# A decoder kernel on eight cores: wo loaded early, the context strand in seven steps, and products with the identity in PE's waits

## The chip, the cores and the metric

The kernel runs on one Trainium2 chip, on all 8 of its cores, as one launch. Each core computes one of the 8 batch elements and exchanges nothing with the others. The metric is the time of the launch on the device in microseconds, which is that of the slowest core. The engines of a core are called PE (matmul), DVE (vector), ACT (activations), POOL (GpSimd) and SP (which here only issues DMAs). Each runs its own instructions strictly in the order in which they were written, and waits on semaphores for the others.

## The reference

For one batch element `x` is 256 tokens by 128 features, and `ctx` is 256 by 128. Everything is float32. Six blocks follow each other, each with a residual and a layer norm:

```python
x = LN(x + linear_attention(x, Wq, Wk, Wv, Wo))    # 64 heads of 64 within one token: relu(q), relu(k), kv = k^T v, out @ Wo
x = LN(x + cross_attention(x, ctx))                # 16 heads of 8, softmax
x = LN(x + moe_relu(x))                            # 8 experts of 256, top 2
x = LN(x + gated_delta(x))                         # conv, 4 heads, recurrence over 256 tokens
q = elu(x @ Wq.T) + 1;  k = elu(ctx @ Wk.T) + 1;  v = ctx @ Wv.T
x = LN(x + q * ((k*v + cumsum(k*v)) / cumsum(k)))  # the prefix part depends on ctx alone
x = LN(x + moe_silu(x) + shared(x))                # 8 experts of 256, top 2, and one shared of 512
```

The parts on `ctx` alone (keys and values of the cross attention, the ratio of the running sums) depend on nothing that is computed from `x`.

## The kernel before

The 256 tokens are two tiles of 128, t = 0 and 1. The work is written as strands, one per stage and tile, each a generator for each engine that yields a name at the end of each step: F (products of x with Wk, Wq and Wv), G0 and G1 (the per-token attention outputs in five groups, "out"), W0 and W1 (the product with wo, eight slots, then fold and norm), X (everything that depends on ctx alone), C0 and C1 (cross attention and first experts), D (projection, convolution and gates of the delta block), S0 and S1 (its preparation "gm", "decay", "kk", six levels of a triangular inverse, then u, u2, u3, o, state) and T0 and T1 (its output, the prefix block, the second experts).

A table, ORDER, fixes by hand in which order the steps of the strands are written: `F:18 X:1` is 18 steps of F and then one of X. All engines follow the same table, so a step of X between two steps of F puts its PE instructions between those of F on PE and its DVE instructions between those of F on DVE. An engine never passes a waiting instruction.

F begins with 16 products for the keys (L335), which DVE accumulates (L379); then q and v parts alternate (L344), two banks of PSUM each. DVE takes the q parts (L389) and ACT the v parts (L360). In G, DVE divides three of the five groups (L452, L453, L456); two go by a copy of ACT (L437) and a product of POOL (L464) through one staging tile. The product with wo (L478) waits for all groups of its tile.

X has four steps. On PE these are the matmuls for the keys (L546), the values (L551), the prefix part (L555, L556) and a folded weight (L561, L562). On DVE the fourth step, "prefix2", holds all of L596 to L610: a halving of constants, two products, two scans, a reciprocal, two products and the copies of the folded weight. It stands between the second and third group of G0.

DMAs are issued by SP. The weights of q, k and v fill `wqkv_sb` as three areas of 16 KB per partition. wo comes as four chunks of two DMAs of 0.5 MB each (L1515) into the areas of q and v; each chunk waits until F has used that part of both. The first experts' weights (L1518) come into the area of k after the product with wo of tile 0, the second experts' (L1522) later still.

In the delta block PE runs the projections (L911, L912), waits for the convolution on DVE (L1117) and ACT, runs the gate products (L918, L921, L924), then gm (L933), decay (transposes, L940), kk (L952) and the levels (L966, L977, L978). In T0 a transpose called the turn (L536) stands behind each layer norm, L1260 is the query of the prefix block, L1264 its output, L1271 and L1286 the second experts; L986, L994 and L1006 are u, u2 and o of tile 1's strand S1, which run between them.

## Time and profile before

| | |
|---|---|
| three runs | 268.79, 270.04, 270.55 us, median 270.04 |
| the profiled execution | 270.72 us |
| its span, the slowest core (core 2) | 268.0 us |
| spans of the eight cores | 259.0 to 268.0 us |
| mean granted TensorE clock of core 2 | 0.860 |
| PE, PE weight load, DVE, ACT, POOL busy | 207.2, 177.3, 140.0, 73.4, 32.6 us |
| the chain that ended last | PE 56%, DVE 22%, issue 12%, ACT 4% |
| instruction packets for PE (queue q8) | 24, of 16 KB |

The stages of core 2: loading and F until about 55 us, G and W until about 99, cross attention and first experts until about 157, the preparation of the delta block until about 182, its levels until about 206, the tails until 265. A matmul of float32 is two records of PE, each with a weight load. A clock of 1.00 in a row of the profile is 2.4 GHz, 0.50 is 1.2 GHz. "Issue" in the chain or as a releaser is time in which the engine waited for nothing that the profile shows.

### The profile page before, as it was taken

Reading aid. Unit: us, or ns where it says so; the run is one execution under the profiler, and the core shown is the slowest. Engines: PE = TensorE matmul, PEld = TensorE weight load, DVE = VectorE, ACT = ScalarE, POOL = GpSimd, SP = SyncE. Lnnn points to the kernel's source line nnn. Section 1 sums busy time; section 2 is a strip of 40 time slices with the busy share of each in tenths; the row PEclk is TensorE's granted clock in tenths of the full one; section 3 lists DMA queues with packets and bytes.
Section 4 is the critical chain, followed back from the end, with each engine's and each line's share of the span. In section 5 each row is a group of like instructions: output and inputs, shape, how many; then the busy total and the mean of one; then the engine's idle time right before and its main releaser. Section 6 shows DMA issues by size and latency. Waiting matters only on the chain.

```text
span 268.0 us, 7740 instructions; the slowest of 8 cores (259.0 to 268.0 us)
## 1 busy us (share of the span) xinstructions
PE 207.2 (77%) x3004; PEld 177.3 (66%) x3004; DVE 140.0 (52%) x391; ACT 73.4 (27%) x192; POOL 32.6 (12%) x42
## 2 busy tenths in 40 slices
PE   2999999935189898677989837498896778796962
PEld 2888989924189776555979725166795567685851
DVE  3672342342953336173135744757455457777683
ACT  1003323301102000333445405421311034454440
POOL 0000000001233400100000010235302120010000
PEclk9999999995559999795599955758999659999997
DMA  6999998760000350000006800000000000000000
GB/s 152 294 281 323 279 188 170 170 153 10 0 5 2 90 230 4 2 1 2 2 0 216 370 5 0 0 4 1 6 2 2 0 1 2 0 2 2 0 1 20
DMA packets 4995, 20.07 MB, mean 75 GB/s; under 512 B 480, under 2 KB 1376, under 8 KB 4576
## 3 DMA queue, kind: packets, MB, share of 16 engines
q1 hardware_dynamic: 4816, 19.45, 25.2%
q8 instruction: 24, 0.39, 0.6%
q10 hardware_dynamic: 144, 0.13, 0.2%
q14 instruction: 11, 0.09, 0.1%
HBM read 19.45 MB, written 0.13 MB: 73 GB/s over the span
## 4 chain that ended last, share of the span: by engine, by line
PE 56%; DVE 22%; issue 12%; ACT 4%; POOL 2%; DMA 1%; DVEq 1%; POOLq 0%; ACTq 0%
PE front L344 11%; PE front L335 6%; PE front L478 5%; DVE q_sb L1422 3%; PE front L424 2%; DVE q_sb L1428 2%; PE back L697 2%; PE back L715 1%; DMA x_inT<-in_xT 1%; PE front L697 1%; ACT q_sb L1345 1%; PE front L668 1%; PE front L715 1%; PE back L658 1%; PE front L640 1%
## 5 line engine op out<-in xcount | busy, mean ns | idle before, releaser
L344 PE MATMUL front<-x_inT,wqkv_sb 128*64 128x128 f32 x512 | 29.2, 274 | 0.0
L344 PEld LDWEIGHTS front<-x_inT,wqkv_sb 128*64 128x64 f32 x512 | 27.9, 137 | 1.5 <-issue 1.0
L1286 PE MATMUL back<-xT,v_sb 128*128 128x128 f32 x120 | 19.2, 299 | 3.1 <-DVE q_sb L1422 2.6
L389 DVE SCALAR_TENSOR_TENSOR q_sb<-front,ksum 128x1024 f32<-128x1024 f32 x8 | 9.8, 1225 | 20.6 <-PE front L344 20.6
L527 POOL TENSOR_TENSOR mv<-mv,mhalf 128x1 f32<-128x1 f32 x12 | 6.6, 548 | 113.9 <-DVE mv L523 113.9
L1286 PEld LDWEIGHTS back<-xT,v_sb 128*128 128x128 f32 x120 | 16.6, 207 | 4.6 <-issue 4.3
L335 PE MATMUL front<-x_inT,wqkv_sb 128*128 128x256 f32 x64 | 15.7, 411 | 5.0 <-DMA x_inT<-in_xT 5.0
L424 PE MATMUL front<-v_sb,q_sb 64*64 64x66 f32 x360 | 9.0, 264 | 13.5 <-DVE o_sb L456 6.1
L360 ACT ACTIVATE v_sb<-front 128x1024 f32<-128x1024 f32 x8 | 8.4, 1051 | 36.2 <-PE front L344 36.2
L335 PEld LDWEIGHTS front<-x_inT,wqkv_sb 128*128 128x128 f32 x64 | 13.3, 210 | 7.0 <-issue 5.0
L478 PE MATMUL front<-wqkv_sb,o_sb 64*64 64x128 f32 x512 | 17.2, 281 | 0.9 <-DVE o_sb L456 0.5
L424 PEld LDWEIGHTS front<-v_sb,q_sb 64*64 64x64 f32 x360 | 8.3, 176 | 14.4 <-issue 14.4
L478 PEld LDWEIGHTS front<-wqkv_sb,o_sb 64*64 64x64 f32 x512 | 14.9, 138 | 2.5 <-issue 2.2
L464 POOL TENSOR_TENSOR o_sb<-f_h,rnorm 128x896 f32<-128x896 f32 (+1 forms) x4 | 9.8, 2456 | 52.3 <-DVE rnorm L453 52.3
L1345 ACT ACTIVATE q_sb<-back,small_sb 128x128 f32<-128x128 f32 x30 | 9.3, 362 | 15.2 <-DVE q_sb L1428 10.4
L379 DVE SCALAR_TENSOR_TENSOR f_h<-front,f_h 128x512 f32<-128x512 f32 x15 | 10.4, 692 | 3.7 <-DVE f_h L379 2.1
L437 ACT ACTIVATE f_h<-front 128x924 f32<-128x924 f32 (+1 forms) x4 | 3.5, 886 | 29.3 <-PE front L424 22.3
L1304 PE MATMUL front<-v_sb,q_sb 128*128 128x128 f32 x40 | 6.9, 294 | 5.8 <-DVE q_sb L1428 5.3
L1422 DVE SCALAR_TENSOR_TENSOR q_sb<-back,small_sb,q_sb 128x128 f32<-128x128 f32 x30 | 9.1, 345 | 3.8 <-ACT q_sb L1345 3.0
L1224 POOL TENSOR_TENSOR wqkv_sb<-wqkv_sb,small_sb 128x256 f32<-128x256 f32 x12 | 9.6, 821 | 10.2 <-DVE wqkv_sb L1132 6.2
L1304 PEld LDWEIGHTS front<-v_sb,q_sb 128*128 128x128 f32 x40 | 5.2, 190 | 7.5 <-issue 7.3
L1428 DVE SCALAR_TENSOR_TENSOR q_sb<-q_sb 128x256 f32<-128x256 f32 x20 | 8.3, 419 | 0.1
(360 smaller groups left out, 416.7 us busy)
## 6 DMA issues: line engine op xcount, KB each, us to landing
wqkv_sb<-in_w_qkv SPq DMA_DIRECT2D x4, 1024.0 KB, 21.3
wqkv_sb<-in_w_o SPq DMA_DIRECT2D x8, 512.0 KB, 7.2
v_sb<-in_g_w SPq DMA_DIRECT2D x1, 3840.0 KB, 14.3
wqkv_sb<-in_w_qkv SPq DMA_DIRECT2D x8, 256.0 KB, 6.9
wqkv_sb<-in_f_w SPq DMA_DIRECT2D x1, 2048.0 KB, 8.0
small_sb<-in_small SPq DMA_DIRECT2D x1, 1519.0 KB, 21.3
small_sb<-in_small SPq DMA_DIRECT2D x1, 836.0 KB, 11.6
x_inT<-in_xT ACTq DMA_DIRECT2D x1, 128.0 KB, 3.7
```

What stands on the lines that cost most here:

```text
L335: mm = nc.tensor.matmul(fb[m % 4][:, k * S:(k + 1) * S], wqkv_sb[:, 0, (2 * m + k) * P:(2 * m + k + 1) * P], x_inT[:, :], start=True, stop ...
L344: mm = nc.tensor.matmul(double[half * HALF:(half + 1) * HALF, i // 4, (i % 4) * P:(i % 4 + 1) * P], wqkv_sb[:, w, (8 * m + i) * HA:(8 * m ...
L379: ins = nc.vector.scalar_tensor_tensor(acc, bank[:, :], 0.0, acc, ALU.max, ALU.add)
L389: ins = nc.vector.scalar_tensor_tensor(q_sb[:, :, 8 * m:8 * m + 8], double[:, :, :].rearrange("p b (i u) -> p u (b i)", u=P), 0.0, ksum[:, ...
L424: mm = nc.tensor.matmul(double[ch * HALF:(ch + 1) * HALF, h, k * VW:(k + 1) * VW], q_sb[rows, u, :], v_sb[rows, u, :], start=True, stop=True)
L464: nc.gpsimd.tensor_tensor(out_place(t, first, count), slots(stage, count)[:, :, :, 0:HA].rearrange("p h n j -> p j h n"), rnorm[:, t, i % ...
L478: mm = nc.tensor.matmul(double[jh * HALF:(jh + 1) * HALF, ch, 0:D], o_sb[rows, t, jh * (HA // 2) + j, :], wo_sb[rows, jh * (HA // 2) + j, ...
L1286: mm = nc.tensor.matmul(hidden_bank(t, e, w)[:, tile(kf)], g_sb[:, w, a:a + P], xT[:, tile(t)], start=True, stop=True)
L1304: mm = nc.tensor.matmul(bank[2 + place[0]][:, tile(place[1])], hs[:, t, j % 2, kf, :], g_sb[:, 2, a:a + P], start=(kf == 0 and j <= E), st ...
L1345: ins = nc.scalar.activation(h1s[:, t, e % 2, kf, :], hidden_bank(t, e, 0)[:, tile(kf)], ACT.Identity, bias=b1[:, n:n + 1], scale=0.5)
L1422: ins = nc.vector.scalar_tensor_tensor(h1s[:, t, e % 2, kf, :], hidden_bank(t, e, 1)[:, tile(kf)], b3[:, n:n + 1], h1s[:, t, e % 2, kf, :] ...
L1428: nc.vector.scalar_tensor_tensor(hs[:, t, j % 2], hs[:, t, j % 2], 1.0, h1s[:, t, j % 2], ALU.add, ALU.mult).then_inc(tsem["h_ready"][t], 1)
```

## The change

There are four parts.

First, wo comes earlier. Its first two chunks go into the area of k, which is free after the 16 key products; the last two go into the first halves of the q and v areas. The first experts' weights move to the second halves of q and v, still after wo_filled of tile 0. The semaphores of the chunks are others, and `w_pe` reads from two views.

Second, the context strand X has seven steps. On DVE "prefix2" is cut into four: halving and two products; the two scans; the reciprocal; the rest. All steps stand within F.

Third, a strand K is new. It has 18 steps on PE alone, each of three matmuls of the 128x128 identity with itself, into a PSUM bank that nobody reads before it is written again, with no wait and no semaphore: 54 products, 8 steps in the preparation and 10 in the first tail.

Fourth, ORDER is written anew throughout.

```diff
+KEEP_PREP, KEEP_TAIL, KEEP = 8, 10, 3
-    "X": ["keys", "values", "prefix", "prefix2"],
+    "X": ["keys", "values", "prefix", "prefix2", "prefix3", "prefix4", "prefix5"],
+    "K": ["keep"] * (KEEP_PREP + KEEP_TAIL),
...
-    F:18 X:1 F:5 X:1 F:2 X:1 F:8 G0:2 X:1 G0:3 G1:1 W0:1 G1:1 W0:3 G1:2 W0:3 G1:1 W0:2 W1:2 W0:1 W1:1 C0:2 W1:1 C0:1
+    F:18 X:1 F:5 X:2 F:3 X:2 F:2 X:1 F:2 X:1 F:3 G0:5 G1:2 W0:2 G1:1 W0:1 G1:1 W0:2 G1:1 W0:3 W1:2 W0:2 W1:2 C0:1
...
-        wo_sb = wqkv_sb[:, 1:3, :].rearrange("p w (j n) -> p (w j) n", n=P)
-        f_sb = wqkv_sb[:, 0, :].rearrange("p (w n) -> p w n", w=2)
+        wo_early = wqkv_sb[:, 0, :].rearrange("p (w j n) -> p w j n", w=2, n=P)
+        wo_later = wqkv_sb[:, 1:3, 0:HA * HA // 2].rearrange("p w (j n) -> p w j n", n=P)
+        f_sb = wqkv_sb[:, 1:3, HA * HA // 2:]
...
+            yield "prefix2"
             ones = one[:, :].to_broadcast([P, S])
             nc.vector.tensor_tensor_scan(p_kp[:, :], ones, p_t[:, :], 0.0, ALU.mult, ALU.add)
             chain(nc.vector.tensor_tensor_scan(p_ratio[:, :], ones, p_kv[:, :], 0.0, ALU.mult, ALU.add))
+            yield "prefix3"
             nc.vector.reciprocal(p_kp[:, :], p_kp[:, :])
+            yield "prefix4"
...
+        def k_pe(pe):
+            for n in range(KEEP_PREP + KEEP_TAIL):
+                place = fb[0][:, 0:P] if n < KEEP_PREP else bb[1][:, 0:P]
+                for _ in range(KEEP):
+                    nc.tensor.matmul(place, ident, ident, start=True, stop=True)
+                yield "keep"
...
                 for k in range(W_CHUNKS):
-                    last = 2 * (k + 1) - 1
-                    sp.wait_ge(sem["front_filled"], max(uses.index(("q", last)), uses.index(("v", last))) + 1)
+                    if k == 0:
+                        sp.wait_ge(sem["front_filled"], KU)
+                    elif k >= W_CHUNKS // 2:
+                        last = 2 * (k - W_CHUNKS // 2 + 1) - 1
+                        sp.wait_ge(sem["front_filled"], max(uses.index(("q", last)), uses.index(("v", last))) + 1)
```

DVE in the loading stage and the first output groups, before, from the last q parts of F on (`q_sb<-front,ksum`); `rnorm` and `o_sb` are the groups of G0:

```order
L389 SCALAR_TENSOR_TENSOR q_sb<-front,ksum 128x128x8 x4
L452 TENSOR_SCALAR rnorm<-front 128x14
L453 RECIPROCAL rnorm<-rnorm 128x14
L456 TENSOR_TENSOR o_sb<-front,rnorm 128x128x7
L452 TENSOR_SCALAR rnorm<-f_h 128x14
L453 RECIPROCAL rnorm<-rnorm 128x14
L596 TENSOR_SCALAR small_sb<-small_sb 128x78
L598 SCALAR_TENSOR_TENSOR qpad<-back,qpad 128x256
L599 TENSOR_TENSOR qpad<-back,qpad 128x256
L601 SCALAR_TENSOR_TENSOR qpad<-one,qpad 128x256
L602 SCALAR_TENSOR_TENSOR p_ratio<-one,qpad 128x256
L603 RECIPROCAL qpad<-qpad 128x256
```

and of the change, from q3 on:

```order
L394 SCALAR_TENSOR_TENSOR q_sb<-front,ksum 128x128x8
L601 TENSOR_SCALAR small_sb<-small_sb 128x78
L603 SCALAR_TENSOR_TENSOR qpad<-back,qpad 128x256
L604 TENSOR_TENSOR qpad<-back,qpad 128x256
L607 SCALAR_TENSOR_TENSOR qpad<-one,qpad 128x256
L608 SCALAR_TENSOR_TENSOR p_ratio<-one,qpad 128x256
L394 SCALAR_TENSOR_TENSOR q_sb<-front,ksum 128x128x8
L610 RECIPROCAL qpad<-qpad 128x256
L394 SCALAR_TENSOR_TENSOR q_sb<-front,ksum 128x128x8
L612 TENSOR_TENSOR p_ratio<-p_ratio,qpad 128x256
L613 TENSOR_TENSOR p_ratio<-p_ratio,qpad 128x256
```

The context work has moved from between the groups of G0 to between the q parts of F.

PE in the preparation of the delta block, before, from the projections to the first level:

```order
L911 MATMUL back<-xT,small_sb 128x256
L912 MATMUL front<-xT,small_sb 128x256
L918 MATMUL front<-small_sb,wqkv_sb 128x8 x2
L921 MATMUL back<-small_sb,wqkv_sb 128x384 x2
L924 MATMUL front<-small_sb,wqkv_sb 128x192 x2
L933 MATMUL back<-wqkv_sb,small_sb 128x512
L940 MATMUL back<-small_sb,o_sb 128x128 x3
L952 MATMUL back<-wqkv_sb 128x256 x4
L966 MATMUL back<-small_sb,wqkv_sb 64x64 x8
```

and of the change (L941 is the identity product):

```order
L919 MATMUL back<-xT,small_sb 128x256
L920 MATMUL front<-xT,small_sb 128x256
L941 MATMUL front<-small_sb 128x128 x6
L926 MATMUL front<-small_sb,wqkv_sb 128x8 x2
L929 MATMUL back<-small_sb,wqkv_sb 128x384 x2
L932 MATMUL front<-small_sb,wqkv_sb 128x192 x2
L941 MATMUL front<-small_sb 128x128 x6
L951 MATMUL back<-wqkv_sb,small_sb 128x512
L941 MATMUL front<-small_sb 128x128 x3
L958 MATMUL back<-small_sb,o_sb 128x128 x3
L970 MATMUL back<-wqkv_sb 128x256 x4
L941 MATMUL front<-small_sb 128x128 x9
```

Nothing of the real work has changed places here; 24 products stand between it.

PE in the first tail, before, from u of S1 (L986) to the first expert of T0 (L1286):

```order
L986 MATMUL front<-wqkv_sb 64x48 x4
L536 MATMUL back<-small_sb,res 128x128
L994 MATMUL front<-o_sb,wqkv_sb 64x48 x4
L1260 MATMUL back<-xT,small_sb 128x128
L986 MATMUL front<-wqkv_sb 64x48 x4
L1264 MATMUL back<-small_sb,o_sb 128x128
L1006 MATMUL front<-o_sb,wqkv_sb 128x48 x4
L536 MATMUL back<-small_sb,res 128x128
L1271 MATMUL back<-small_sb,xT 128x8
L1286 MATMUL back<-xT,v_sb 128x128 x4
```

and of the change:

```order
L1004 MATMUL front<-wqkv_sb 64x48 x4
L941 MATMUL back<-small_sb 128x128 x9
L1012 MATMUL front<-o_sb,wqkv_sb 64x48 x4
L541 MATMUL back<-small_sb,res 128x128
L1004 MATMUL front<-wqkv_sb 64x48 x4
L1278 MATMUL back<-xT,small_sb 128x128
L941 MATMUL back<-small_sb 128x128 x3
L1024 MATMUL front<-o_sb,wqkv_sb 128x48 x4
L941 MATMUL back<-small_sb 128x128 x3
L1282 MATMUL back<-small_sb,o_sb 128x128
L941 MATMUL back<-small_sb 128x128 x12
L541 MATMUL back<-small_sb,res 128x128
```

Here u2 of S1 now stands ahead of the turn of T0 and o of S1 ahead of the output of the prefix block, and 27 products stand between them; three more follow behind the last row.

## Rows read from the trace of the kernel before

**Rows 1.** The page: head, busy time, TensorE's clock in 40 slices, instruction queue.

```profile
span 268.0 us, 7740 instructions; the slowest of 8 cores (259.0 to 268.0 us)
...
PE 207.2 (77%) x3004; PEld 177.3 (66%) x3004; DVE 140.0 (52%) x391; ACT 73.4 (27%) x192; POOL 32.6 (12%) x42
...
PEclk9999999995559999795599955758999659999997
...
q8 instruction: 24, 0.39, 0.6%
```

**Rows 2.** The cores: core 4, span and mean granted clock.

```profile
core 4: 264.5 us, clock 0.878
```

**Rows 3.** Timeline, core 2, 50 to 66 us: start, duration, engine, line, operation [idle before].

```profile
54.28 1.18 SPq L1515 DMA_DIRECT2D wqkv_sb<-in_w_o  x2
...
63.35 0.70 PE L424 MATMUL front<-v_sb,q_sb 64*64 64x66 f32 x12 [5.92 <-issue]
```

**Rows 4.** DMA queues, core 2: 55 to 60.7 us, then 60.7 to 62.2 us.

```profile
q1 hardware_dynamic: 282, 1.05, 83.3%
...
q8 instruction: 1, 0.02, 5.0%
```

**Rows 5.** Timeline, core 4, 56 to 75 us.

```profile
58.13 1.87 PE L424 MATMUL front<-v_sb,q_sb 64*64 64x66 f32 x112 [1.48 <-DVE q_sb L389]
...
61.60 0.15 DVE L596 TENSOR_SCALAR small_sb<-small_sb 128x78 f32<-128x78 f32 x1
...
64.52 0.83 ACT L437 ACTIVATE f_h<-front 128x792 f32<-128x792 f32 x1 [3.46 <-POOL o_sb L464]
64.91 0.66 DVE L602 TENSOR_TENSOR_SCAN p_ratio<-one,qpad 128x256 f32<-128x256 f32 x1
...
68.55 0.15 DVE L610 TENSOR_SCALAR neg_a<-neg_a 128x4 f32<-128x4 f32 x1
...
70.31 1.60 PE L424 MATMUL front<-v_sb,q_sb 64*64 64x66 f32 x48 [7.50 <-DVE o_sb L456]
...
70.72 2.29 POOL L464 TENSOR_TENSOR o_sb<-f_h,rnorm 128x768 f32<-128x768 f32 x1 [6.29 <-DVE rnorm L453]
...
73.97 1.10 PE L478 MATMUL front<-wqkv_sb,o_sb 64*64 64x128 f32 x32 [0.52 <-DVE o_sb L456]
```

**Rows 6.** Timeline, core 2, DVE in the loading stage.

```profile
50.75 1.23 DVE L389 SCALAR_TENSOR_TENSOR q_sb<-front,ksum 128x1024 f32<-128x1024 f32 x1 [2.33 <-PE front L344]
```

**Rows 7.** Stretches, core 2: length, PE, PEld, DVE, ACT, POOL busy, PEclk, DMA share, GB/s.

```profile
30.00:60.00 30.00, 25.94 (x510) 24.52 (x507) 10.82 (x13) 7.06 (x9) 0.00 (x0) 0.99 0.81 188
```

**Rows 8.** Stretches, core 2, preparation and first tail.

```profile
162.00:168.80 6.80, 6.21 (x14) 3.98 (x14) 3.75 (x14) 3.38 (x10) 0.00 (x0) 0.50 0.00 0
...
172.30:182.40 10.10, 8.36 (x79) 5.77 (x79) 6.51 (x15) 2.03 (x7) 3.53 (x4) 0.50 0.01 2
...
209.80:220.00 10.20, 8.06 (x37) 6.97 (x38) 5.77 (x22) 2.11 (x8) 1.94 (x3) 0.50 0.00 1
```

**Rows 9.** Timeline, core 2, PE in the preparation.

```profile
162.59 1.00 PE L918 MATMUL front<-small_sb,wqkv_sb 128*128 128x8 f32 x4 [2.76 <-DVE wqkv_sb L1071]
...
163.44 2.91 PE L921 MATMUL back<-small_sb,wqkv_sb 128*128 128x384 f32 x4
...
173.83 1.12 PE L966 MATMUL back<-small_sb,wqkv_sb 64*64 64x64 f32 x16 [2.34 <-DVE wqkv_sb L1136]
```

**Rows 10.** Timeline, core 2, PE in the first tail.

```profile
208.81 0.30 PE L536 MATMUL back<-small_sb,res 128*128 128x128 f32 x1 [2.04 <-DVE res L531]
...
212.48 1.91 PE L1006 MATMUL front<-o_sb,wqkv_sb 128*128 128x48 f32 x8
...
215.26 0.45 PE L536 MATMUL back<-small_sb,res 128*128 128x128 f32 x1 [0.87 <-DVE res L531]
```

**Rows 11.** The chain that ended last, core 2, 128 to 146 us: eight records at half and at full clock.

```profile
129.67 1.91 PE back L697 x8
...
144.42 0.89 PE front L697 x8
```

39 lines of the change are left out of this document (21 added, 18 removed).

## The prediction

> **What bounds it now.** I read the page first, then the cores, then the stretches in which PE waits. The profiled execution took 270.72 us, its slowest core 268.0 [rows 1], so 2.7 us lie around the span; the median of the runs is 270.04, 0.7 below the execution on which the sum is made. The page's clock row shows TensorE at half speed in four places behind the loading stage, and PE is busy 77% of the span [rows 1]: neither PE alone nor a transfer bounds it, but a chain that changes engines. The cores differ by 9 us: core 4 has 264.5, core 2 has 268.0 [rows 1, 2]. A launch is as long as its slowest core, so core 4 matters as much as core 2.
>
> Core 2 differs by one stall. Inside the first output groups PE stands 5.92 us with "issue", waiting for no semaphore; ahead of it the last two wo pieces (0.5 MB each) are issued at 54.28 [rows 3]. From 55 to 60.7 the data queue fills the DMA engines; the next instruction packet of 16 KB (q8) starts only behind it, and PE goes on about a microsecond after [rows 4]. I read this as instruction fetch waiting behind wo. Core 4 does not have it.
>
> Core 4 has another, which all cores have in some length: PE waits 7.50 us for an o_sb product of DVE, because DVE works off the context strand ("prefix2", L596 to L610, from 61.60 to 68.70) between two output groups; POOL's second product then starts at 70.72, and the wo products at 73.97 [rows 5].
>
> The third place is the preparation and the first tail: PEclk is 0.50 from 162 to 168.8 (the page's row shows it from about 155), from 172.3 to 182.4 and from 209.8 to 220.0, each behind or around waits of PE [rows 1, 8 to 10].
>
> **The change, part by part.**
>
> 1. *The context strand goes into the loading stage.* There DVE has one 1.23 us product every 3.55 us and is idle 2.33 of them [rows 6]. The pieces in their new places: halving, two products and both scans behind q3, about 4.0 us (61.60 to 65.57 of rows 5), the reciprocal 1.75 us behind q4, the rest about 1.4 us behind q5. The first piece overruns its 2.33 us of idle time, and q4's drain ends some 1.5 us late; PE has 1.8 us of v products before it needs that bank: cost 0 to 0.3 us. I take 0. In PE the two prefix matmuls and the two wd matmuls only change places. What is late next in core 4: ACT's copy, released by POOL's first product, runs 64.52 to 65.35 as now, DVE's reciprocal takes 0.5 us, POOL 2.29 us more: 68.3 instead of 73.01. The wo products then start at 68.3 to 68.6 instead of 73.97, which is 5.4 to 5.7 us. In the new order one output group of tile 1 (0.9 us of PE) stands ahead of them instead of between them. **G = -6.2 us**, between -5 and -7.
>
> 2. *Early wo.* All four parts are issued by about 39 us instead of 54.3. From 30 to 60 us the DMA engines are busy at a share of 0.81 [rows 7], which is 24.3 us at full share; packed together it ends at about 54, just ahead of the output groups. If that holds, core 2's 5.92 us go: -5.9 there, 0 in core 4. PE has 3004 records and as many weight loads for 24 packets [rows 1], some 250 instructions for one. In the loading stage these last about 7 us (two q or v parts in 3.56 us are 128 of them), so a fetch that is a few microseconds late is covered; in the output groups 112 records with their loads last 1.87 us [rows 5] and nothing is covered. **Early = -5.9 us for core 2**, between 0 and -6.5. The Trainium skill ("Runtime: NRT & Kernel Launch", Instruction fetch mechanics) says that an engine fetches its instructions in blocks of 16 KB by a DMA queue of its own while it executes the block before, and that this is mostly hidden. The packet's size in rows 4 agrees, the 5.92 us do not. By that rule the stall had another cause and would stay: the first rival's case.
>
> 3. *Products with the identity, preparation* (eight steps of three). One 128x128 product is two records: at full clock eight records take 0.89 us, at half 1.91 [rows 11], so a product costs 0.22 or 0.48 us, a step 0.67 or 1.43. Two steps behind the proj matmuls (1.3 or 2.9) meet a wait of 2.76 us; three behind the kk matmuls (2.0 or 4.3) meet 2.34 [rows 9]; two ahead of the gm matmul and one behind it have hardly a wait at half clock, but PE's gates work (L921 2.91 us for four records) shrinks by about half at full clock, which makes room for them. So they cost nothing if the clock has come back, up to 2.9 + 1.4 us if not. I take it as back by the gates: PE is then busy without a break from the proj matmuls on, as in the stretches that rows show at 1.00. The worth: PE is busy 6.21 us from 162 to 168.8 and 8.36 us from 172.3 to 182.4 [rows 8]; at full clock about half of it goes, 7 us, of which I credit what does not lie beside DVE and ACT chains, a little under half. **P = -3.0 us**, between +4 and -4.5.
>
> 4. *The same, first tail* (ten steps). Three (2.0 or 4.3 us) meet the 2.04 us ahead of the turn; four (2.7 or 5.7) meet the wait between the prefix block's output and the turn at 215.26, some 2.7 us, which L1006 fills now from 212.48 on (1.91 us, half that at full clock) and which it leaves to the products; three single ones stand between small operations [rows 10]. PE is busy 8.06 us at half clock from 209.8 to 220.0; about 4 us shrink, half of it on the path. **T = -2.2 us**, between +4 and -3.5.
>
> 5. The 108 added records and their weight loads (216 instructions) fill one more instruction packet or two; in the waits they are hidden. The rest of the new order (the context attention and both expert stages) moves single steps by one or two places: 0, with 2 us either way, since the page's clock row already shows half-clock slices there that fall differently in each core.
>
> Sum for core 2: 268.0 - 6.2 - 5.9 - 3.0 - 2.2 = 250.7. For core 4: 264.5 - 6.2 - 3.0 - 2.2 = 253.1. Core 4 is the slower one: 253.1 + 2.7 = 255.8, **256 us**, 5% below.
>
> **The rivals.**
> A. *The fetch stall stays, or another core gets it.* For it: the wo transfer may end after 55 (the share is 0.81 now and need not become 1), and any of eight cores suffices. Against: nothing is issued after 39 us. Time: 268.0 - 6.2 - 5.2 + 2.7 = 259.3, with a shorter stall 257. The Trainium skill ("DMA: Bandwidth & Descriptors", Queues, rings and completion order) has each DMA engine alternate between its queues packet by packet, by which a fetch would never wait for a whole backlog; rows 4 show it waiting. Chance 20%.
> B. *The clock does not come back, and the products hide in the waits.* Then P and T are about 0 to +2: 264.5 - 6.2 + 1 + 2.7 = 262. For it: the clock fell at 155 in a gap ahead of the first product. Chance 12%.
> C. *Slower than before: the products themselves are the wait.* In-order on PE and at half clock, 54 products take 54 x 0.48 = 26 us; the four waits named above cover 2.76 + 2.34 + 2.04 + 2.7 = 9.8. If none of the other 16 us is hidden: 264.5 - 6.2 + 16 + 2.7 = 277. It reaches the time before at 9.7 us of uncovered products and is 1% above it at 12.4, so about 20 to 26 of the 54 must stand open at half clock. Against: at full clock all take 12 us, near the cover. Chance 4%.
> D. *A better one*: every core's clock holds longer than I credit, 249 to 251. Chance 6%. That the change does nothing (the semaphores order the work anyway) is 3%.
>
> My forecast, 251 to 259, has the remaining 55%.
>
> **Numbers.** Predicted 256. The range of 80% leaves out C, the no-effect case, the outermost of D and of B: 250 to 264. About 1% (2.7 us) is what a measurement of this kernel can tell from no change. Faster by over 1% (below 267.3): forecast, A, B, D, 93%; within 1%: 3%; slower: 4%.
>
> **What the changed profile would show.** G right: DVE's context lines between the q products before 52 us, the 7.50 us wait gone, wo products by 69 in core 4, no wait of PE over 0.5 us for q4's drain in the loading stage. Early right: no "issue" wait of PE above 2 us before the wo products in any core, DMA share near 1 until about 52 and then empty. P right: PEclk 1.00 from about 162 to 196, L921 near 1.4 us. T right: PEclk 1.00 around L1006. Wrong would be: an "issue" gap of PE in the loading stage (fetches crowded out by wo), PEclk 0.50 under the identity products with the gm matmul or the turn starting behind them, or a half-clock stretch that only moves to the experts.

## The result and the profile after

The change took 261.58 us in the median of four runs (259.75 to 262.53); the kernel before, run beside it, took 269.75 (268.79 to 270.55). The ratio is 0.969 with a 95% interval of 0.963 to 0.975. So it is faster, and inside my range of 250 to 264, but 5.6 us above the 256 predicted and outside my forecast's own 251 to 259. The profiled execution took 261.59 us, its slowest core 260.0. In some executions the cores of one die, or of both, are granted a lower clock and take a few per cent longer; the ratios with an interval leave out those in which this stands out, the medians in us do not.

The page of the change, the rows that answer to [rows 1]: head, busy time, TensorE's clock and the DMA engines in 40 slices of 6.5 us, the instruction queue, and the costliest group, which is that of the q and v products.

```profile
span 260.0 us, 7955 instructions; the slowest of 8 cores (254.6 to 260.0 us)
...
PE 209.6 (81%) x3112; PEld 183.5 (71%) x3112; DVE 138.2 (53%) x391; ACT 73.6 (28%) x192; POOL 32.4 (12%) x42
...
PEclk9999999999579988799599959999999999999996
DMA  6999999910000550000007900000000000000000
...
q8 instruction: 25, 0.41, 0.7%
...
L349 PE MATMUL front<-x_inT,wqkv_sb 128*64 128x128 f32 x512 | 30.4, 274 | 1.8 <-issue 1.8
```

Three things are to be seen. Behind slice 20 the clock row has a single 5, at the preparation's start, and then nothing but 9 up to the last slice, where before a 5, 5, 7, 5 stood at the preparation and a 6, 5 at the first tail. The DMA row stays at 9 up to 52 us and is nearly empty from there: wo is packed as I wanted. And L349, the q and v products of the loading stage, has idle time put down to "issue": that is new, and I had named it as the sign that fetches are crowded out.

The cores of the change: span and mean granted clock of core 4.

```profile
core 4: 256.5 us, clock 0.967
```

Its clock was 0.878 [rows 2]. To see where time went I took from each trace, for each core, the start or end of PE's own stage marks, and of these the median of the eight cores (us; the last level ends with the last matmul of L966, in the change L984):

```
mark (median of 8 cores)    before  change  length of the stage up to it: before, change
first output group starts     56.9    59.9      56.9   59.9    +3.0
wo products start             72.8    72.9      15.9   13.0    -2.9
wo products end               99.1    97.4      26.3   24.5    -1.8
first experts end            146.5   145.4      47.4   48.0    +0.6
proj matmul starts           151.0   150.0       4.5    4.6    +0.1
last level ends              197.3   193.1      46.3   43.1    -3.2
end                          262.0   257.6      64.7   64.5    -0.2
slowest core                 268.0   260.0
```

The median core gained 4.4 us, the slowest 8.0, because the 6 us by which core 2 stood above the median are now 2.4. Within the gain stands a loss of 3.0 us in the loading stage. It has two faces, first in core 2. The timeline of the change, PE in the loading stage and the first output groups (start, duration, engine, line, operation [idle before]):

```profile
46.44 7.18 PE L349 MATMUL front<-x_inT,wqkv_sb 128*64 128x128 f32 x123 [0.62 <-issue]
55.54 1.96 PE L349 MATMUL front<-x_inT,wqkv_sb 128*64 128x128 f32 x31 [1.93 <-issue]
58.98 1.63 PE L429 MATMUL front<-v_sb,q_sb 64*64 64x66 f32 x95 [1.48 <-DVE q_sb L394]
62.52 1.17 PE L429 MATMUL front<-v_sb,q_sb 64*64 64x66 f32 x65 [1.91 <-issue]
```

The same core's DMA queues from 40 to 44.5 us, then from 48 to 52, then from 52 to 54.5:

```profile
q1 hardware_dynamic: 270, 0.97, 101.9%
q8 instruction: 1, 0.02, 1.8%
...
q1 hardware_dynamic: 252, 0.92, 101.2%
...
q1 hardware_dynamic: 122, 0.43, 65.9%
...
q8 instruction: 1, 0.02, 3.2%
```

The data queue fills the engines throughout, at a share of 1.0 (101.9% and 101.2% of the 16 engines in the first two stretches). An instruction packet passes all the same, at 43.7 us, with 2.6 MB of wo and other data still to come behind it; none passes from 48 to 52; the next one starts at 52.8, as wo drains, lands at 54.06, and PE goes on at 55.54. So a full data queue does not stop the fetches, it makes them late. The third packet behind 20 us shows by how much: it starts at 39.1 to 40.7 us in the eight cores of the kernel before, and at 43.7 to 46.4 in those of the change. This is the pattern of [rows 3, 4], now before the output groups instead of among them, shorter, and in nearly every core: between 20 and 56 us no core of the kernel before has an "issue" gap of PE; in the change their sum is 1.3 to 2.6 us in seven of eight, and the eighth, core 4, has one of 1.66 us that ends at 56.32.

The other face, in core 4, 56 to 75 us of the change, to be read against [rows 5]:

```profile
56.32 1.97 PE L349 MATMUL front<-x_inT,wqkv_sb 128*64 128x128 f32 x31 [1.66 <-issue]
...
63.58 1.17 PE L429 MATMUL front<-v_sb,q_sb 64*64 64x66 f32 x65 [2.18 <-issue]
...
64.18 0.94 ACT L442 ACTIVATE f_h<-front 128x924 f32<-128x924 f32 x1 [8.51 <-PE front L429]
...
65.89 2.61 POOL L469 TENSOR_TENSOR o_sb<-f_h,rnorm 128x896 f32<-128x896 f32 x1 [37.88 <-DVE rnorm L458]
...
70.24 2.29 POOL L469 TENSOR_TENSOR o_sb<-f_h,rnorm 128x768 f32<-128x768 f32 x1 [1.75 <-DVE rnorm L458]
...
72.79 3.49 PE L483 MATMUL front<-wqkv_sb,o_sb 64*64 64x128 f32 x64
```

The 7.50 us wait for the context strand is gone, as predicted. But the first output group starts at 59.77, 1.6 us later than before, and 1.64 us into it PE runs out of instructions for 2.18 us. The second half of that group comes late, and with it ACT's copy and POOL's product, which in core 4 of the kernel before were 4 us earlier:

```profile
60.13 0.94 ACT L437 ACTIVATE f_h<-front 128x924 f32<-128x924 f32 x1 [4.13 <-PE front L424]
...
61.83 2.60 POOL L464 TENSOR_TENSOR o_sb<-f_h,rnorm 128x896 f32<-128x896 f32 x1 [35.19 <-DVE rnorm L453]
```

POOL's second product starts at 70.24, where it was 70.72 [rows 5]: up to there the fetches took nearly all that the strand gave back. The wo products start 1.2 us sooner in this core (72.79 instead of 73.97).

The preparation in core 4 of the change, by stretches (length, PE, PEld, DVE, ACT, POOL busy, PEclk, DMA share, GB/s), and a row of PE's timeline in it:

```profile
148.00:152.00 4.00, 3.83 (x16) 3.28 (x16) 1.99 (x4) 0.45 (x2) 0.00 (x0) 0.62 0.00 0
152.00:160.00 8.00, 6.17 (x35) 4.70 (x35) 5.34 (x20) 4.56 (x13) 0.00 (x0) 1.00 0.00 0
160.00:190.00 30.00, 25.58 (x535) 22.11 (x537) 20.38 (x54) 8.08 (x25) 11.67 (x15) 1.00 0.02 4
...
153.07 1.54 PE L929 MATMUL back<-small_sb,wqkv_sb 128*128 128x384 f32 x4
```

The clock is back by 152, and the gate products take 1.54 us where they took 2.91 [rows 9].

### The profile page after: what moved, and what is told of

It reads as the page before. It is cut to its first block, busy times and chain, and to the rows that moved or that the text cites. A ratio compares the mean times of both kernels' runs of the same rounds, so it can differ in the third digit from the quotient of the medians.

```text
span 260.0 us, 7955 instructions; the slowest of 8 cores (254.6 to 260.0 us)
## 1 busy us (share of the span) xinstructions
PE 209.6 (81%) x3112; PEld 183.5 (71%) x3112; DVE 138.2 (53%) x391; ACT 73.6 (28%) x192; POOL 32.4 (12%) x42
## 4 chain that ended last, share of the span: by engine, by line
PE 56%; DVE 19%; issue 13%; ACT 5%; POOL 2%; DMA 2%; DVEq 1%; POOLq 0%; ACTq 0%
PE front L349 11%; PE front L340 6%; PE front L483 5%; PE back L941 3%; DVE q_sb L1440 3%; DVE q_sb L1446 2%; PE front L429 2%; ACT q_sb L1363 2%; DMA x_inT<-in_xT 2%; PE back L705 2%; PE front L705 1%; PE back L723 1%; PE front L676 1%; DVE res L912 1%; PE front L723 1%
## 5 line engine op out<-in xcount | busy, mean ns | idle before, releaser
L349 PE MATMUL front<-x_inT,wqkv_sb 128*64 128x128 f32 x512 | 30.4, 274 | 1.8 <-issue 1.8
L349 PEld LDWEIGHTS front<-x_inT,wqkv_sb 128*64 128x64 f32 x512 | 28.4, 137 | 3.8 <-issue 3.5
L1304 PE MATMUL back<-xT,v_sb 128*128 128x128 f32 x120 | 18.0, 284 | 4.4 <-DVE q_sb L1440 3.0
L483 PE MATMUL front<-wqkv_sb,o_sb 64*64 64x128 f32 x512 | 18.2, 289 | 3.6 <-issue 3.6
L340 PE MATMUL front<-x_inT,wqkv_sb 128*128 128x256 f32 x64 | 16.5, 425 | 5.3 <-DMA x_inT<-in_xT 5.3
L1304 PEld LDWEIGHTS back<-xT,v_sb 128*128 128x128 f32 x120 | 15.1, 191 | 6.4 <-issue 6.1
L483 PEld LDWEIGHTS front<-wqkv_sb,o_sb 64*64 64x64 f32 x512 | 15.7, 144 | 5.1 <-issue 4.9
L384 DVE SCALAR_TENSOR_TENSOR f_h<-front,f_h 128x512 f32<-128x512 f32 x15 | 10.4, 691 | 4.5 <-PE front L340 2.4
## 6 DMA issues: line engine op xcount, KB each, us to landing
wqkv_sb<-in_w_o SPq DMA_DIRECT2D x8, 512.0 KB, 18.8
```

What stands on the lines that cost most here:

```text
L340: mm = nc.tensor.matmul(fb[m % 4][:, k * S:(k + 1) * S], wqkv_sb[:, 0, (2 * m + k) * P:(2 * m + k + 1) * P], x_inT[:, :], start=True, stop ...
L349: mm = nc.tensor.matmul(double[half * HALF:(half + 1) * HALF, i // 4, (i % 4) * P:(i % 4 + 1) * P], wqkv_sb[:, w, (8 * m + i) * HA:(8 * m ...
L384: ins = nc.vector.scalar_tensor_tensor(acc, bank[:, :], 0.0, acc, ALU.max, ALU.add)
L483: mm = nc.tensor.matmul(double[jh * HALF:(jh + 1) * HALF, ch, 0:D], o_sb[rows, t, jh * (HA // 2) + j, :], (wo_early, wo_later)[j // (HA // ...
L1304: mm = nc.tensor.matmul(hidden_bank(t, e, w)[:, tile(kf)], g_sb[:, w, a:a + P], xT[:, tile(t)], start=True, stop=True)
```

## The experiments

All kernels were compared with the kernel before on the same chip, in three studies of four. In the second study (x_only, back_only, prep_only, old_middle) the cores were granted 0.81 over much of the span, in the kernel before as well (mean clock 0.79 to 0.82 in nearly all of its cores), so that its times are some 10 us longer; its ratios are used, and its stages are compared only with each other. Each edit is shown against the change. The kernels of the second and third study have the edit of wo_late as well, except change_again; it is not shown again. The marks of all kernels (medians of eight cores, one profiled execution each):

```
                  G starts  wo starts  wo ends  experts  proj   last   end   slowest   ratio to before
                                                end             level                  (95% interval)
before              56.9     72.8       99.1    146.5   151.0  197.3  262.0   268.0    1
the change          59.9     72.9       97.4    145.4   150.0  193.1  257.6   260.0    0.969  (0.963-0.975)
study 1
wo_late             56.9     69.2       94.3    142.7   147.3  190.3  254.9   255.8    0.9646 (0.959-0.971)
wo_paced            57.3     68.9       93.4    141.8   146.4  189.5  254.9   257.5    0.9645 (0.956-0.973)
no_keep             58.8     71.0       96.4    144.8   149.4  195.1  260.1   265.0    0.9955 (0.991-1.000)
wo_only             59.4     77.5      103.7    152.8   157.4  203.8  267.6   269.0    1.0109 (1.000-1.021)
study 2 (clock 0.81)
x_only              64.3     75.4      104.0    155.0   159.7  206.3  270.3   273.0    0.9889 (0.983-0.995)
back_only           63.6     79.7      107.9    159.6   164.3  207.8  272.8   274.0    0.9880 (0.984-0.992)
prep_only           64.9     76.9      102.5    154.6   159.3  203.2  268.7   271.9    0.9679 (0.960-0.976)
old_middle          64.3     75.5      104.3    156.0   160.5  203.6  268.5   272.0    0.984, by medians
study 3
change_again        59.2     71.5       94.9    143.1   147.8  190.4  255.3   258.6    0.9769 (0.973-0.981)
wo_late_again       57.0     69.2       93.7    141.3   145.8  189.0  254.2   256.8    0.9705 (0.967-0.974)
bridge              56.9     69.4       94.3    141.2   146.4  189.7  255.2   259.8    0.9744 (0.969-0.980)
bridge_old_tail     56.9     69.7       94.2    142.2   147.3  191.2  256.2   261.6    0.9796 (0.975-0.984)
```

The theory for the lost 3 us was that wo's traffic keeps instruction fetches waiting; the rival was that the context strand makes DVE late in the loading stage.

**wo_late**: the wo chunks wait as they did before.

```diff
-                    if k == 0:
-                        sp.wait_ge(sem["front_filled"], KU)
-                    elif k >= W_CHUNKS // 2:
-                        last = 2 * (k - W_CHUNKS // 2 + 1) - 1
-                        sp.wait_ge(sem["front_filled"], max(uses.index(("q", last)), uses.index(("v", last))) + 1)
+                    last = 2 * (k + 1) - 1
+                    sp.wait_ge(sem["front_filled"], max(uses.index(("q", last)), uses.index(("v", last))) + 1)
```

> The change, with each wo chunk waiting again until the loading stage has used the second part of q and v behind it (as before); the places in memory, the order and the identity products are those of the change. Theory 1 (early wo keeps the DMA engines full from 30 to 54 us and PE's instruction fetches wait behind it, inside the loading stage): the 'issue' gaps of PE between q and v parts go, and the first output group starts at about 57 us instead of 59.9 (median of cores, 56.9 before); the stall ahead of the wo products may come back in one or two cores. So about 259 where no core has it, 261 to 265 where one has. Theory 2 (the context strand in the loading stage costs the 3 us, by DVE being late): the first output group stays at 59.9 and the time at 261 or above.

Measured: 258.26 us, ratio 0.9646; the first output group starts at 56.9, as before. The context strand is still in the loading stage, so it costs nothing there, and the 3.0 us are wo's. The third instruction packet is back at 38.0 to 41.4 us. Core 4 of wo_late, the same places as above:

```profile
56.80 1.88 PE L429 MATMUL front<-v_sb,q_sb 64*64 64x66 f32 x112 [1.48 <-DVE q_sb L394]
...
58.79 0.94 ACT L442 ACTIVATE f_h<-front 128x924 f32<-128x924 f32 x1 [4.13 <-PE front L429]
...
60.49 2.61 POOL L469 TENSOR_TENSOR o_sb<-f_h,rnorm 128x896 f32<-128x896 f32 x1 [34.94 <-DVE rnorm L458]
...
64.46 1.25 PE L429 MATMUL front<-v_sb,q_sb 64*64 64x66 f32 x33 [1.39 <-issue]
...
64.85 2.31 POOL L469 TENSOR_TENSOR o_sb<-f_h,rnorm 128x768 f32<-128x768 f32 x1 [1.74 <-DVE rnorm L458]
...
65.51 1.85 PE L429 MATMUL back<-v_sb,q_sb 64*64 64x66 f32 x53
...
69.06 1.98 PE L483 MATMUL front<-wqkv_sb,o_sb 64*64 64x128 f32 x64
```

Here ACT copies and POOL multiplies where I had put them: the second POOL product ends 10.4 us behind the first output group's start, and I had counted 10.2. Yet the wo products start 12.3 us behind it, since a fetch (1.39 us) and a fall of the clock delay the next group: 53 records take 1.85 us at half clock, where 112 took 1.87 at full clock [rows 5]. The 5.92 us stall of core 2 did not come back in any of the sixteen cores profiled with this kernel (wo_late and wo_late_again). A shorter "issue" gap, 0.6 to 2.5 us, stands in each of the sixteen between the start of the output groups and the wo products. In seven cores of the kernel before there is none: the wait for the context strand stood there in its place.

**wo_paced**: the eight wo DMAs are issued singly, each behind one or two parts of the loading stage.

```diff
+                        sp.wait_ge(sem["front_filled"], (20, 21, 23, 24, 26, 27, 29, 30)[2 * k + ch])
```

> The change, with the eight wo DMAs of 0.5 MB each issued one by one, at 20, 21, 23, 24, 26, 27, 29 and 30 filled parts of the loading stage (about 30 to 50 us), so that hardly more than one stands in the queue. Theory 1: a fetch waits for at most one such DMA, no 'issue' gap over 0.5 us in the loading stage, first output group at about 57, and no stall behind it either since the last lands by about 54: 258 to 259. Theory 2 (context strand): no change, 261 to 262. A third: any wo traffic in this stage delays the fetches, whatever the backlog: gaps remain, 260 to 262.

Measured: ratio 0.9645 (two executions), the same as wo_late; the first output group at 57.3, and "issue" gaps before 56 us in one core of eight (1.3 us). So it is the backlog that matters, not that wo moves in this stage at all.

**no_keep**: no identity products.

```diff
-KEEP_PREP, KEEP_TAIL, KEEP = 8, 10, 3
+KEEP_PREP, KEEP_TAIL, KEEP = 8, 10, 0
```

> The change with no identity products at all (the strand's steps issue nothing); order and wo are those of the change. Theory K (the products bring the clock back to 1.00 in the preparation, so the levels and gates run at full speed): PEclk 0.50 returns in the preparation and first tail, from gates to the last level about 41 instead of 38 us and the tail longer too, about 266 in all. Rival (the gain behind the experts comes from the new order of S and T): 261 to 262, and the stage times stay. Second rival: the products cost more than they give: 259 or below.

Measured: 268.01 us, ratio 0.9955. In the launch nearly all of the change's gain goes with the products. In the median core it is over half: 262.0 before, 260.1 here, 257.6 in the change. Core 4 of no_keep by stretches, the last one the first tail:

```profile
148.00:162.00 14.00, 9.75 (x22) 5.64 (x22) 7.51 (x24) 4.86 (x14) 0.46 (x1) 0.53 0.00 0
165.00:175.00 10.00, 9.22 (x95) 6.77 (x95) 6.39 (x15) 2.32 (x7) 3.05 (x4) 0.51 0.01 2
199.00:213.00 14.00, 10.40 (x50) 8.97 (x50) 6.87 (x28) 3.00 (x11) 2.37 (x4) 0.52 0.00 1
```

These are 0.50 again, as in [rows 8]. From the proj matmul to the end this kernel needs 110.7 us and the change 107.6; that is 3.1 us. The launch lost more, 0.9955 against 0.969, some 7 us (5 against the ratio that the change had in study 3). The remainder stands in front of the proj matmul or between the cores (core 5 of this execution is 4.9 us above the median; its wo products take 28.7 us, the median core's 25.4); the code there is the same, so I can't name its cause.

**wo_only**: the kernel before with early wo and nothing else. Its ORDER is that of before, and the strand's four last steps stand together where "prefix2" stood.

```diff
-KEEP_PREP, KEEP_TAIL, KEEP = 8, 10, 3
+KEEP_PREP, KEEP_TAIL, KEEP = 8, 10, 0
-    F:18 X:1 F:5 X:2 F:3 X:2 F:2 X:1 F:2 X:1 F:3 G0:5 G1:2 W0:2 G1:1 W0:1 G1:1 W0:2 G1:1 W0:3 W1:2 W0:2 W1:2 C0:1
+    F:18 X:1 F:5 X:1 F:2 X:1 F:8 G0:2 X:4 G0:3 G1:1 W0:1 G1:1 W0:3 G1:2 W0:3 G1:1 W0:2 W1:2 W0:1 W1:1 C0:2 W1:1
...
```

> The kernel before with early wo alone: the order of before throughout, the context strand's fourth step between the second and third output group, no identity products. Theory 1: 'issue' gaps in the loading stage, first output group near 60 instead of 56.9 in the median of cores; the 5.92 us stall of core 2 is gone, so the slowest core is about 3 us longer than the median of before and the time 267 to 269, about the same as before. Theory 2 (early wo costs nothing in the loading stage): first output group at 57, all cores as the quicker ones of before, 264.

Measured: ratio 1.0109 (1.0004 to 1.0214, from two executions). Early wo alone makes the kernel about 1% slower, by an interval that only just leaves out no change: the median core goes from 262.0 to 267.6, the slowest only from 268.0 to 269.0, since the outlier is gone. PE of core 0:

```profile
48.02 7.23 PE L349 MATMUL front<-x_inT,wqkv_sb 128*64 128x128 f32 x123 [1.09 <-issue]
...
72.65 1.60 PE L429 MATMUL front<-v_sb,q_sb 64*64 64x66 f32 x48 [7.92 <-DVE o_sb L461]
```

The first output group starts 2.5 us later; 3 us into it another "issue" gap follows (1.59 us in core 0), and the wo products start 4.7 us later than before.

**x_only**: the kernel before with the context strand in the loading stage. F and X as in the change, the rest of ORDER as before, late wo, KEEP 0.

```diff
-    F:18 X:1 F:5 X:2 F:3 X:2 F:2 X:1 F:2 X:1 F:3 G0:5 G1:2 W0:2 G1:1 W0:1 G1:1 W0:2 G1:1 W0:3 W1:2 W0:2 W1:2 C0:1
+    F:18 X:1 F:5 X:2 F:3 X:2 F:2 X:1 F:2 X:1 F:3 G0:2 G0:3 G1:1 W0:1 G1:1 W0:3 G1:2 W0:3 G1:1 W0:2 W1:2 W0:1 W1:1
...
```

> The kernel before with the context strand in seven steps in the loading stage and nothing else: order of before behind it, wo chunks waiting as before (at the change's addresses), no identity products. My prediction's term G: the wo products start 5.4 to 6.2 us sooner after the first output group (15.9 us before in the median of cores, so 9.7 to 10.5) and the kernel is 6 us faster than before, 262. Rival (the output groups are bound by PE's instruction supply or by POOL's product once DVE is free): 12 to 13.5 us, 2.5 to 4 us faster, and the later stages give part of it back: 265 to 267.

Measured: ratio 0.9889, 3 us. The kernel of the same study that has the front of before is back_only. There the wo products start 16.1 us behind the first output group, in x_only 11.1, so 5.0 us sooner; they end 39.7 us behind it instead of 44.3, and the experts 90.7 instead of 96.0 by the medians of the table. The strand's gain is thus about 5 us and is kept up to the experts' end; the launch shows 3, the median core of the executions 4 (274.3 before, 270.3). In back_only no core has an "issue" gap between the two marks, in x_only each has one of 0.6 to 2.3 us: with the wait for DVE gone, the fetch that it covered shows. The page of x_only shows the lower clock:

```profile
PEclk9988888888858888685588865657999759999997
```

**back_only**: front of before, back of the change with its 54 products.

```diff
-    F:18 X:1 F:5 X:2 F:3 X:2 F:2 X:1 F:2 X:1 F:3 G0:5 G1:2 W0:2 G1:1 W0:1 G1:1 W0:2 G1:1 W0:3 W1:2 W0:2 W1:2 C0:1
+    F:18 X:1 F:5 X:1 F:2 X:1 F:8 G0:2 X:4 G0:3 G1:1 W0:1 G1:1 W0:3 G1:2 W0:3 G1:1 W0:2 W1:2 W0:1 W1:1 C0:2 W1:1
...
```

> The front of before (loading to the experts, context strand's last four steps between the second and third output group, late wo) with the back of the change (all 54 identity products, its order of preparation and tails). If the identity products are worth 3 us in the preparation and the tail gives none: projections to the end 107.6 us as in the change without early wo (111.0 before), time 3 to 3.5 us under before. If the two levels of clock are worth more where they come later: over 4 us. If the gain hung on the front's new order: under 1 us.

Measured: ratio 0.9880, 3.3 us; from the proj matmul to the end 108.5 us against 110.6 in x_only, which has neither products nor the new order there. The median core of the executions gains 1.5 us. The back is worth 1.5 to 3.3 us by itself, less than the 5.2 that I had put on P and T.

**prep_only**: wo_late without the 30 products of the first tail.

```diff
-                for _ in range(KEEP):
+                for _ in range(KEEP if n < KEEP_PREP else 0):
```

> wo_late without the 30 identity products of the first tail (the 24 of the preparation stay). If the tail's products give nothing, as the stage times say (last level to the end 64.7 us before, 64.5 with them): 258 again, stage 64.5 to 65. If they carry the tail's clock (my term T): stage 66 to 67 and 260 to 261. If they only delay the turn of the first tail (query of the prefix block 6.6 us behind the last level with them, 5.5 before): stage 63 to 64, 257.

Measured: ratio 0.9679 (0.960 to 0.976), not to be told from wo_late. The half-clock stretch of the tail is back in every core; core 2 of prep_only, then the first tail of core 2 in old_middle, which has the products:

```profile
203.00:217.00 14.00, 10.62 (x51) 9.05 (x49) 7.27 (x31) 3.44 (x13) 2.15 (x3) 0.52 0.01 2
```

```profile
205.00:219.00 14.00, 13.51 (x140) 12.39 (x140) 6.76 (x24) 2.17 (x8) 2.52 (x4) 1.00 0.00 1
```

The clock does what I said, and the time hardly follows. From the last level to the end prep_only takes 65.5 us, old_middle and back_only with all products 64.9 and 65.0, x_only in the old order with none 64.0.

**old_middle**: wo_late with the order of before from the first output group to the experts.

```diff
-    F:18 X:1 F:5 X:2 F:3 X:2 F:2 X:1 F:2 X:1 F:3 G0:5 G1:2 W0:2 G1:1 W0:1 G1:1 W0:2 G1:1 W0:3 W1:2 W0:2 W1:2 C0:1
+    F:18 X:1 F:5 X:2 F:3 X:2 F:2 X:1 F:2 X:1 F:3 G0:2 G0:3 G1:1 W0:1 G1:1 W0:3 G1:2 W0:3 G1:1 W0:2 W1:2 W0:1 W1:1
...
```

> wo_late with the order of before from the first output group to the experts (G, W, C), the rest as in wo_late. New order worth something: the expert stage ends later than 142.7 us (median of cores of wo_late), by 1 to 3. New order costs (the 2.93 us wait ahead of tile 1's turn, context products standing still behind it): it ends 1 to 3 us sooner, and the kernel is the fastest so far, 256. Both about equal: within 1 us of wo_late.

Measured: 274.61 us against 279.0 of before, 0.984 by the medians, with no interval on record. prep_only, which has the new order there and fewer products, has 271.36 us, 0.973 by the same measure. The new order of the middle is worth about 1.2% in the launch, and not nothing, as I had written. Most of it stands in the wo products: from the first output group to their end 40.0 us in old_middle, 37.6 in prep_only. That 2.4 us go with it there is measured; how it does so was not tested. It is not for free in the attention behind: in the change PE waits 2.93 us there ahead of tile 1's turn, since two reductions of DVE stand on either side of that tile's layer norm. Core 0 of the change:

```profile
101.83 2.36 DVE L797 TENSOR_REDUCE nmax<-back 128x4 f32<-128x1024 f32 x2
...
104.10 0.34 DVE L536 TENSOR_SCALAR res<-res,mv 128x128 f32<-128x128 f32 x1
...
104.58 0.45 PE L541 MATMUL front<-small_sb,res 128*128 128x128 f32 x1 [2.93 <-DVE res L536]
```

**change_again** is the change itself; **wo_late_again** is wo_late, with which the last study's kernels are compared. No lines differ from the change and from wo_late.

> The change itself, beside wo_late_again on the same chip. Theory 1 (early wo costs 3 us in the loading stage and saves only what one core's stall costs): 1 to 1.5% above wo_late_again, first output group 2.5 to 3 us later in the median of cores. If early wo pays in the slowest core: equal or below.

> wo_late once more, as the base of this comparison: ratio to before about 0.965, against about 0.970 to 0.975 for the change.

Measured on one chip: 260.21 us (ratio 0.9769, 0.973 to 0.981) against 258.32 (0.9705, 0.967 to 0.974). Early wo costs 1.9 us in the launch, 0.65% by the ratios, whose intervals only just overlap; the expected 1 to 1.5% was too much. The first output group is 2.2 us later. Some of it comes back in this pair, since the wo products end only 1.2 us later. Over the executions of the pair the median core takes 255.2 us with early wo and 255.1 without: what it costs in the launch here is a wider spread (the slowest core stands 3.3 us above the median one on the mean, and 1.7 without).

**bridge**: wo_late with five more steps of products, in the two waits between the experts and the proj matmuls.

```diff
-KEEP_PREP, KEEP_TAIL, KEEP = 8, 10, 3
+KEEP_PREP, KEEP_TAIL, KEEP = 13, 10, 3
-    C0:1 C1:1 C0:2 C1:1 C0:1 C1:1 C0:1 C1:2 C0:2 C1:1 C0:1 C1:2 C0:1 C1:2 C0:1 C1:1 C0:1 C1:4 C0:1 C1:2 C0:1 C1:2
-    D:1 K:2 D:1 K:2 S0:1 K:1 S0:2 K:3 S0:1 S1:1 S0:1 S1:1 S0:2 S1:1 S0:2 S1:1 S0:2 S1:2 S0:2 S1:1 S0:2 S1:1 S0:1
+    C0:1 C1:1 C0:2 C1:1 C0:1 C1:1 C0:1 C1:2 C0:2 C1:1 C0:1 C1:2 C0:1 C1:2 C0:1 C1:1 C0:1 C1:4 C0:1 C1:2 C0:1 C1:1
+    K:3 C1:1 K:2 D:1 K:2 D:1 K:2 S0:1 K:1 S0:2 K:3 S0:1 S1:1 S0:1 S1:1 S0:2 S1:1 S0:2 S1:1 S0:2 S1:2 S0:2 S1:1 S0:2
...
```

> wo_late with five more steps of identity products (15 products): three ahead of tile 1's last turn behind the experts, where PE waits 2.36 us, and two between that turn and the proj matmuls (0.52 us of wait). If the half-clock stretch of 7 to 10 us that begins at the end of the experts (146 to 153 us) comes from those waits: it goes, the gate matmuls (L929) take 1.4 us in every core, and from the experts' end to the last level takes about 1 to 2 us less: 0.995 of wo_late. If the stretch comes whatever PE does in the waits: PEclk 0.50 under the new products, which then take 0.48 us each and delay the proj matmuls by 3 to 5 us: 1.01 to 1.02 of wo_late.

Measured: 259.33 us, ratio 0.9744 against 0.9705 of wo_late_again; no gain, perhaps a loss. Core 0 of bridge:

```profile
141.88 2.17 PE L941 MATMUL front<-small_sb 128*128 128x128 f32 x18
...
150.09 0.85 PE L926 MATMUL front<-small_sb,wqkv_sb 128*128 128x8 f32 x4 [1.84 <-DVE wqkv_sb L1089]
150.79 2.91 PE L929 MATMUL back<-small_sb,wqkv_sb 128*128 128x384 f32 x4
```

The products in both waits run at full clock (18 records in 2.17 us), and the proj matmuls too. The fall comes all the same, later, behind the next wait: the gate products stand at half clock, 2.91 us. In core 0 of wo_late_again it fell under the proj matmuls and was over before the gates (1.54 us). Three of the eight cores show this; in the others the stretch is gone. From the experts' end to the last level both kernels need about the same (48.5 and 47.7 us), because the chain there is DVE's convolution (L1089) and not PE. Both of my expectations missed: neither was the stretch simply gone, nor did it come under the new products.

**bridge_old_tail**: bridge with the order of before behind the first levels and no tail products.

```diff
-KEEP_PREP, KEEP_TAIL, KEEP = 13, 10, 3
+KEEP_PREP, KEEP_TAIL, KEEP = 13, 0, 3
...
-    K:3 C1:1 K:2 D:1 K:2 D:1 K:2 S0:1 K:1 S0:2 K:3 S0:1 S1:1 S0:1 S1:1 S0:2 S1:1 S0:2 S1:1 S0:2 S1:2 S0:2 S1:1 S0:2
+    K:3 C1:1 K:2 D:1 K:2 D:1 K:2 S0:1 K:1 S0:2 K:3 S0:1 S1:1 S0:2 S1:1 S0:1 S1:1 S0:2 S1:1 S0:1 S1:1 S0:2 S1:1 S0:1
...
```

> bridge with the order of before behind the first levels (preparation's second tile and both tails) and without the 30 products of the first tail. If the tail's products and its new order only trade against each other (last level to the end: 64.7 us before, 64.5 in the change, 65.0 without products): within 0.5% of bridge, PEclk 0.50 back at the first tail. If the products only delay the turn there: 1 us faster than bridge. If they carry the tail (my term T): 2 us slower.

Measured: 260.61 us, ratio 0.9796 against 0.9744: 1.3 us slower by the medians, with intervals that overlap. By the marks the tail itself is no longer: 65.0 us from the last level to the end, 65.5 in bridge; this kernel is behind because its proj matmul starts 0.9 us later and its levels take 0.6 us more. So the tail's products together with their order are worth between nothing and some 1.5 us.

The fastest kernels are thus wo_late (0.9646 and 0.9705 in two studies), which is the change without early wo, and wo_paced beside it (0.9645).

## Why the prediction was right or wrong

The direction and the range were right, the forecast itself was too low (5% forecast, 3% measured), and of its five steps only the third held in mechanism and size. The sum was made on core 4, 264.5 us and 2.5 above the median core, and gave 253.1; the slowest core of the change, 2.4 above the median, has 260.0. The 6.9 us between them are, by the marks of the median core: 3.0 in the loading stage, 1.5 of G (4.7 instead of 6.2), 2.0 of T, 0.6 in attention and experts, less 0.2 of P. The 2.7 us around the span came out as 1.6, so the launch is off by 5.8 from the sum's 255.8, and by 5.6 from the 256.

*Step 1, the context strand, G = -6.2.* Right in mechanism: the strand costs nothing in the loading stage, PE has no wait for q4's drain, the 7.50 us are gone, and the POOL chain ends where I counted it (wo_late). Mis-sized: the wo products start 5.0 us sooner with the strand alone (x_only), 3.7 in wo_late, and 2.9 in the change. I had priced POOL's chain as the only one; PE's own next group, delayed by a fetch (0.6 to 2.5 us in wo_late, 1.9 to 2.2 in the change) and in wo_late by a fall of the clock, ends later. My step 2 says that in the output groups no fetch is covered, but this sum has no term for one. In the change the two together (groups and wo products) gained 4.7, of which about 2.4 belong to the new order of the middle.

*Step 2, early wo, -5.9 for core 2 and 0 elsewhere.* This step failed. The stall of core 2 is gone, and with it the core that stood out. That fetches wait behind wo holds: between 20 and 56 us the four kernels with all of wo in the queue by 44 us (the change, change_again, no_keep, wo_only) have such gaps in seven or eight of eight cores each, up to 2.1 us; in the two profiles of wo_late one core of sixteen has over 0.4 us. Rival A came in another form, shorter and in nearly every core instead of one, and its time, 257 to 259.3, was not met either. But "a fetch that is a few microseconds late is covered" was wrong: I set the 7 us that a packet's instructions last against a delay of a few microseconds, and did not ask how much of these 7 us a fetch already takes, nor how much longer it takes once all of wo is in the queue. Each wo piece landed a median of 18.8 us after its issue, where it took 8.1 in wo_paced and 6.8 in wo_late. A fetch does not wait that long, but long enough: the third packet behind 20 us starts at 42.4 to 47.0 us in the four kernels with early wo and at 38.0 to 41.4 in the kernel before and both profiles of wo_late.

The price is 2.2 to 3.0 us in the median core against 6 us in one core of eight, and wo_late shows that the 6 us go without it. Why core 2 alone had the stall before, the packets show: in the seven other cores one starts between 1.2 us ahead of the last two wo pieces and 0.2 us behind the first of them (issued at 55.1 to 56.7), in core 2 one starts at 48.4 and the next only at 60.8, behind both. Why its fetches fall at other times is not known.

The Trainium skill ("Runtime: NRT & Kernel Launch", Instruction fetch mechanics) has the fetch of the next 16 KB mostly hidden behind the execution of the present one; with late wo the rows agree in the loading stage (no "issue" gap over 0.6 us in sixteen cores), with early wo they do not (0.62 and 1.93 us in core 2). The page of the Trainium skill that I had cited for rival A ("DMA: Bandwidth & Descriptors", Queues, rings and completion order) has each engine alternate between its queues packet by packet, by which a fetch passes within the backlog. The packet at 43.7 us in core 2 of the change agrees; that none passed in the four microseconds from 48 to 52 neither bears it out nor speaks against it, since the trace doesn't show when a packet was asked for.

*Step 3, the preparation, P = -3.0.* Right: from the proj matmul to the last level 46.3 became 43.1, 3.2 us. The clock was back by 152 in core 4, L929 took 1.54 us, and the levels ran at 1.00. Without the products it is 45.7 again.

*Step 4, the first tail, T = -2.2.* The clock came back as predicted, PEclk 1.00 around the o products (L1024 took 0.99 us instead of 1.91), but the time did not: -0.2 us from the last level to the end, and between nothing and 1.5 us by the experiments. I had taken half of PE's shrinkage as lying on the path. The path there is the layer norm between the prefix block's output and the turn. Core 4, PE, of the change and of the kernel before:

```profile
199.60 0.27 PE L1282 MATMUL back<-small_sb,o_sb 128*128 128x128 f32 x1
199.71 2.84 PE L941 MATMUL back<-small_sb 128*128 128x128 f32 x24
202.51 0.30 PE L541 MATMUL back<-small_sb,res 128*128 128x128 f32 x1
```

```profile
208.59 0.44 PE L1264 MATMUL back<-small_sb,o_sb 128*128 128x128 f32 x1 [0.56 <-DVE o_sb L1393]
208.99 1.91 PE L1006 MATMUL front<-o_sb,wqkv_sb 128*128 128x48 f32 x8
211.76 0.45 PE L536 MATMUL back<-small_sb,res 128*128 128x128 f32 x1 [0.87 <-DVE res L531]
```

From the output to the turn 2.9 us now, 3.2 before: PE's half-clock o products stood beside DVE's chain and even had 0.87 us to spare. Shortening them was worth 0.3 us at most. And the query of the prefix block (L1260, now L1278) starts 6.6 us behind the last level instead of 5.5, in every kernel that has the new order and the tail's products (5.9 and 6.3 in prep_only and no_keep, which have the order alone): a cost for which my sum has no term.

*Step 5, the rest of the order, 0.* Wrong by omission; the net error, 1.8 us, lies inside my 2 us either way. The new order saves about 2.4 us in the output groups and wo products and costs about 0.6 in attention and experts. I had treated the middle as unchanged since only single steps move.

Of the signs that I named, those of P and T, those of G but one, and the DMA share came; the wo products by 69 us in core 4 did not (72.79), nor did "no 'issue' wait above 2 us before the wo products in any core" (2.18 us in core 4), and the one that I called wrong, an "issue" gap in the loading stage, did. Rival B is excluded by the clock, C by the time, and D too.

## What to carry to other kernels

A transfer that is issued early is not free because its data is early: it makes the instruction fetches of its core late. Issue it in pieces, so that the queue holds one of them at a time, or as late as its reader allows. Before crediting a faster stretch of an engine, look for the waits at its two ends: a clock that comes back (T) shortened only work that lay beside a layer norm, and the same cure was worth 3.2 us where PE's own products followed each other (P).
